# A dynamic-programming sweep rewritten without loops: both backtracking masks from one VectorE comparison a step, on a Trainium2 core

## The chip, the cores and the metric

The kernel runs on one core of one Trainium2 chip. Its time is the device time of one execution in microseconds (us). Three runs of the kernel before took 417.26, 426.25 and 1078.54 us, the median being 426.25 us. Changes of less than 2% are taken as no difference.

Five engines take part: TensorE (PE; its weight loads are listed as PEld), VectorE (DVE), ScalarE (ACT), GpSimd (POOL) and SyncE (SP), which here only issues DMAs. Each has its own instruction stream; they wait for one another through semaphores, and an instruction raises a semaphore when it is done.

## The reference

There are 4 batches of 256 tokens with 128 features. `x` is aligned to `ctx` by dynamic time warping, the aligned context is added to `x`, and then a feed-forward layer with 8 experts follows.

```python
def _dtw_cost(D):                                   # D: 256 x 256 distances
    row0 = jnp.cumsum(D[0])
    ...
        r = d_ij + jnp.minimum(jnp.minimum(up, left), diag)
    ...
def _backtrack(R, T1, T2):
    def step(carry, _):
        i, j, done = carry
        ...                                         # cd, cu, cl: R at diagonal, up, left (1e30 outside)
        choice = jnp.argmin(jnp.stack([cd, cu, cl]))
        ni = jnp.where(choice <= 1, i - 1, i)
        nj = jnp.where((choice == 0) | (choice == 2), j - 1, j)
    ...
def _align_one(small, large):
    R = _dtw_cost(_pairwise_euclidean(small, large))
    i_idx, j_idx, valid = _backtrack(R, T_small, T_large)
    expanded = jnp.zeros((T_large, d)).at[j_idx].add(small[i_idx] * valid)

x = x + tanh(g_xattn) * vmap(_align_one)(ctx, layernorm(x))
x = x + tanh(g_ffn) * ffn(layernorm(x))             # 8 experts, the best 1 to 6 of them by router and actor
```

## The kernel before

It works in five stages.

**Distances.** TensorE forms the dot products of normalised tokens and context, VectorE adds the squared norms (L618, L625) and ScalarE takes roots (L460). SP stores them as rows of `dist_dram` (L316, four DMAs, two for each half of the tokens), and reads them back skewed as lanes (`Dk`, L323, eight DMAs): a lane is a strip of 16 columns of one batch, lane c lags 2 steps behind lane c-1, and the 16 lanes of batch b lie on partitions 32b to 32b+15. The first four DMAs bring lanes 0 to 7 of each batch with all their steps, the other four bring lanes 8 to 15. Behind them in SP's queue stand the constants, the context `ctxb` and the expert weights.

**Sweep.** 288 steps; in a step each lane computes one row of its 16 columns. VectorE issues three instructions a step: the minimum of two neighbours in the row before (`mring`, L641), a shuffle that hands a lane's last column to the next lane (L643), and a scan along the row (L649: running minimum with the left neighbour, plus the distance). ScalarE brings the distances of 8 steps at a time from `Dk` to `Dring` (L463), up to four groups ahead. For every 8 steps GpSimd makes two differences (`diff`, L367 and L369) and ScalarE their signs as two fp16 mask planes `K` (L469). The first 32 steps are written out; the other 256 run in a loop of 64 steps a turn on VectorE (L655), with loops of 32 steps on ScalarE (L490) and GpSimd (L378). In the same loops ScalarE rounds the expert weights to their high parts (L498, L499) and GpSimd subtracts these for the low parts (L381, L384); GpSimd also makes the low part of the context (L376).

**Masks to block layout.** SP waits for the signs of a chunk of rows (four chunks, ending after rows 96, 192, 240 and 256), stores `K` to `mask_dram` (L337, four DMAs), waits until these have landed, and reads them back by rows of the table (L341, four DMAs). All of a chunk's issues stand behind those of the chunk before. After the last chunk TensorE transposes 32 pieces (L932). ScalarE and VectorE turn them into `up` (L510) and `notleft` (L670); GpSimd computes the exits `exit2` from them (L392, L397).

**Path.** VectorE runs eight rows of labels in each of 32 blocks (L678, L684, L686), a chain over the blocks (L704) and a loop over the rows with `exit2` (L725). TensorE gathers the context along the path (L957, L958).

**Feed-forward.** TensorE's matmuls with high and low parts set the pace to the end (L974 to L976). VectorE forms low parts of activations there (L828).

Of the kernel before, what the change touches and what calls it, by code (L numbers as in the profile page):

```python
# [29 lines left out]
LAG = 2  # L30
GROUP = 8
RING = 4 * GROUP
STEPS = 288
GROUPS = STEPS // GROUP
TURNS = STEPS // RING
# [56 lines left out]
H_IDENT, H_LABEL, H_TWICE, H_TWICE2, H_TWICE4 = 0, 128, 384, 640, 896  # L92
H_WIDTH = 1152


def build(nc, x_tok, ctx_t, ctx_blk, gates, w_gate, w_up, w_down, w_router, w_a1, b_a1, w_a2, b_a2,
# [4 lines left out]
    with ExitStack() as stack:  # L101
# [62 lines left out]
        Dring = sb("Dring", [P, RING, LANE_COLS])  # L164
        ring = sb("ring", [P, RING, LANE_COLS + 1])
        mring = sb("mring", [P, RING, LANE_COLS])
        diff = sb("diff", [P, 2, 2, GROUP, LANE_COLS])
        K = sb("K", [P, LANE_COLS, 2, STEPS + 2], F16)
# [64 lines left out]
        lanes_in = [sem(f"lanes_in_{h}") for h in range(HALVES)]  # L233
# [3 lines left out]
        diff_ready = sem("diff_ready")  # L237
        signs_ready = sem("signs_ready")
        masks_moved = sem("masks_moved")
        w_hi_ready, w_lo_ready = sem("w_hi_ready"), sem("w_lo_ready")  # L240
        masks_psum, notleft_ready, up_ready, exit_ready = map(sem, ("masks_psum", "notleft_ready", "up_ready", "exit_ready"))
        up_label_ready, upsum_ready = sem("up_label_ready"), sem("upsum_ready")
# [22 lines left out]
        def half16(t, at):  # L265
            return t[:, at:at + ROWS]
# [12 lines left out]
        def lanes_load(h, b):  # L279

            lane0, step0 = h * LANES // HALVES, h * LAG * LANES // HALVES
            src = bass.AP(dist_dram.tensor, b * ROWS * D_WIDTH + lane0 * (LANE_COLS * D_WIDTH - LAG) + SKEW + step0,
                          [[LANE_COLS * D_WIDTH - LAG, LANES // HALVES], [D_WIDTH, LANE_COLS], [1, STEPS - step0]])
            lanes = slice(b * QUAD + lane0, b * QUAD + lane0 + LANES // HALVES)
            return Dk[lanes, :, step0:STEPS], src

        def chunk_steps(chunk):

            groups_to = [0] + [-(-(end + SKEW) // GROUP) for end in CHUNK_ENDS]
            return [0 if not g else g * GROUP + 1 for g in groups_to[chunk:chunk + 2]] + [groups_to[chunk + 1]]  # L290

        def mask_store(chunk, b):

            sent, upto, _ = chunk_steps(chunk)
# [839 lines left out]
```

## Time and profile before

| what | value |
|---|---|
| runs | 417.26, 426.25, 1078.54 us |
| profiled execution, first to last instruction (span) | 416.3 us; the fastest run is 1.0 us above it |
| VectorE busy in the span | 308.4 us (74%), 1485 instructions |
| TensorE busy | 168.8 us (41%) |
| ScalarE busy | 149.9 us (36%) |
| GpSimd busy | 91.8 us (22%) |
| sweep, first scan's start to last scan's end | 36.12 to 219.22 us |

The profile comes from one execution. Its own time is not listed apart from the runs; what lies around its span is taken as the 1.0 us between the span and the fastest run. Times of rows count from the span's first instruction. Records of one engine can overlap (below, the shuffle at 62.60 starts before the minimum of 62.50 has ended), so the distance between the starts of two neighbours is what the first takes from the engine's time.

### The profile page before, as it was taken

The page shows a single profiled execution, that of the slowest core. Times are in us where ns is not written, and L with a number is a line of the kernel's source. Part 1 is how long each engine was busy: PE and PEld are TensorE (multiplying, and loading weights), DVE is VectorE, ACT ScalarE, POOL GpSimd, SP SyncE. Part 2 cuts the span into 40 slices and gives each one's busy share as a digit, 9 for nine tenths or more (in the row PEclk, how much of TensorE's full clock was granted, in tenths as well). Part 3 has the DMA queues.
Part 4 walks back from the last instruction along what each step waited for, and adds up shares of the span by engine and source line. Part 5 has one row for each costly group of instructions (what it writes and reads, how often), then busy time and mean ns, then how long its engine had stood idle before and what let it go on. Part 6 is the DMA issues. An engine that isn't in the chain of part 4 may idle for free.

```text
span 416.3 us, 4622 instructions
## 1 busy us (share of the span) xinstructions
PE 168.8 (41%) x689; PEld 111.7 (27%) x689; DVE 308.4 (74%) x1485; ACT 149.9 (36%) x302; POOL 91.8 (22%) x121
## 2 busy tenths in 40 slices
PE   6600000000000000000005301599999999999994
PEld 2400000000000000000001200265766777776762
DVE  6504789996999699969991798877585777667773
ACT  3600463332232223223610500005756555556551
POOL 4000033323132323132410250000343121002130
PEclk9855555555555555555557655599899999999996
DMA  3289950000023000022013000000000000000000
GB/s 119 77 131 105 253 151 1 0 1 2 1 33 56 2 1 1 0 40 39 1 20 28 5 0 5 1 0 0 2 1 1 2 0 0 2 25 2 1 0 25
DMA packets 22876, 11.79 MB, mean 28 GB/s; under 512 B 17644, under 2 KB 21964, under 8 KB 22732
## 3 DMA queue, kind: packets, MB, share of 16 engines
q1 hardware_dynamic: 22700, 10.96, 14.3%
q10 hardware_dynamic: 144, 0.52, 0.3%
q14 instruction: 27, 0.22, 0.2%
q8 instruction: 5, 0.08, 0.1%
HBM read 8.41 MB, written 3.02 MB: 27 GB/s over the span
## 4 chain that ended last, share of the span: by engine, by line
DVE 44%; PE 31%; issue 12%; DMA 7%; ACT 5%; SPq 0%; DVEq 0%; POOL 0%; ACTq 0%; POOLq 0%
DVE ring L649 18%; DVE ring L643 8%; PE bank L974 8%; PE bank L976 7%; PE bank L975 7%; DMA Dk<-dist_dram 5%; DVE mring L641 5%; DVE junk L704 4%; PE bank L891 3%; DVE lab L686 2%; PE bank L1054 2%; DVE lab_e L684 1%; DMA x<-x_tok 1%; DVE act L821 1%; PE bank L957 1%
## 5 line engine op out<-in xcount | busy, mean ns | idle before, releaser
L891 PE MATMUL bank<-warm_in,warm_w 128*128 128x512 f16 x69 | 23.2, 505 | 216.2 <-ACT K L469 203.5
L649 DVE TENSOR_TENSOR_SCAN ring<-mring,ring,Dring 128x16 f32<-128x16 f32 x287 | 86.3, 301 | 3.7 <-ACT Dring L463 3.6
L641 DVE TENSOR_TENSOR mring<-ring 128x16 f32<-128x16 f32 x288 | 62.5, 217 | 18.8 <-issue 8.7
L891 PEld LDWEIGHTS bank<-warm_in,warm_w 128*128 128x128 f16 x69 | 8.1, 123 | 228.8 <-issue 212.6
L821 DVE TENSOR_TENSOR act<-silu,bank 112x512 f32<-112x512 f32 x48 | 32.7, 687 | 32.8 <-ACT silu L539 32.7
L463 ACT ACTIVATE Dring<-Dk 128x128 f32 (+1 forms) x36 | 14.6, 416 | 106.6 <-DVE ring L649 81.4
L367 POOL TENSOR_TENSOR diff<-ring,mring 128x128 f32<-128x128 f32 x36 | 15.6, 433 | 144.5 <-DVE ring L649 131.9
L539 ACT ACTIVATE silu<-bank 112x512 f32<-112x512 f32 x48 | 28.6, 597 | 44.1 <-PE bank L976 44.1
L643 DVE STREAM_SHUFFLE ring<-ring 128x1 f32<-128x1 f32 x288 | 43.3, 150 | 0.5
L974 PE MATMUL bank<-xT_hi,gu_hi 128*112 128x512 f32 x96 | 40.0, 416 | 0.0
L976 PE MATMUL bank<-xT_hi,gu_lo 128*112 128x512 f32 x96 | 38.3, 399 | 0.0
L975 PE MATMUL bank<-xT_lo,gu_hi 128*112 128x512 f32 x96 | 38.1, 397 | 0.0
L469 ACT ACTIVATE K<-diff 128x128 f32 (+1 forms) x72 | 25.9, 408 | 28.8 <-POOL diff L369 28.8
L828 DVE TENSOR_TENSOR act_lo<-act,act_hi 112x512 fp32r<-112x512 f32 x40 | 32.2, 804 | 0.4 <-DVE act L821 0.2
L409 POOL TENSOR_TENSOR acc<-acc,scaled 128x512 f32<-128x512 f32 x12 | 15.4, 1285 | 75.6 <-DVE scaled L840 75.6
L545 ACT ACTIVATE act_hi<-act 112x512 fp32r<-112x512 f32 x48 | 30.0, 624 | 3.3 <-DVE act L821 3.3
L974 PE MATMUL bank<-act_hi,dn_hi 112*128 112x512 f32 x48 | 19.9, 415 | 1.4 <-ACT act_hi L545 1.4
L976 PE MATMUL bank<-act_hi,dn_lo 112*128 112x512 f32 x48 | 19.5, 406 | 0.0
L975 PE MATMUL bank<-act_lo,dn_hi 112*128 112x512 f32 x48 | 19.5, 406 | 0.0
L974 PEld LDWEIGHTS bank<-xT_hi,gu_hi 128*112 128x112 f32 x96 | 17.0, 177 | 8.4 <-issue 3.9
L976 PEld LDWEIGHTS bank<-xT_hi,gu_lo 128*112 128x112 f32 x96 | 16.9, 176 | 5.5
L975 PEld LDWEIGHTS bank<-xT_lo,gu_hi 128*112 128x112 f32 x96 | 17.1, 178 | 4.5
(145 smaller groups left out, 323.7 us busy)
## 6 DMA issues: line engine op xcount, KB each, us to landing
gu_w<-w_gate SPq DMA_DIRECT2D x1, 1344.0 KB, 23.9
gu_w<-w_up SPq DMA_DIRECT2D x1, 1344.0 KB, 28.8
dn_w<-w_down SPq DMA_DIRECT2D x1, 1344.0 KB, 21.8
dist_dram<-DT SPq DMA_DIRECT2D x4, 320.0 KB, 2.8
KT<-mask_dram SPq DMA_DIRECT2D x8, 96.0 KB, 2.4
Dk<-dist_dram SPq DMA_DIRECT2D x4, 144.0 KB
Dk<-dist_dram SPq DMA_DIRECT2D x4, 136.0 KB
mask_dram<-K SPq DMA_DIRECT2D x4, 129.0 KB, 5.3
```

The source lines that it names most:

```text
L469: nc.scalar.activation(K[:, :, plane, cols], diff[:, half, plane].rearrange("p t j -> p j t"), ACT.Sign)\
L539: nc.scalar.activation(silu[:, v % 2, :], bank[v % 2][0:SUB, :], ACT.Silu).then_inc(silu_ready, 1)
L545: nc.scalar.activation(act_hi[:, v % (2 * SUBS), :], act[:, v % 2, :], ACT.Copy).then_inc(act_hi_ready, 1)
L641: nc.vector.tensor_tensor(out=mring[:, u, :], in0=ring[:, before, 0:LANE_COLS], in1=ring[:, before, 1:LANE_COLS + 1], op=ALU.min).then_inc ...
L643: nc.vector.stream_shuffle(out=ring[:, (u + 1) % RING, 0:1], in_=ring[:, before, LANE_COLS:LANE_COLS + 1], mask=mask).then_inc(sweep, 1)
L649: nc.vector.tensor_tensor_scan(out=ring[:, u, 1:LANE_COLS + 1], data0=mring[:, u, :], data1=Dring[:, u, :], initial=halo, op0=ALU.min, op1 ...
L821: nc.vector.tensor_tensor(out=act[:, v % 2, :], in0=silu[:, v % 2, :], in1=bank[2 + v % 2][0:SUB, :], op=ALU.mult).then_inc(act_ready, 1)
L828: nc.vector.tensor_tensor(**low_operands(v)).then_inc(act_lo_ready, 1)
L891: last = mm(bank[at][:], warm_w[:], warm_in[:], start=True, stop=True)
L974: mm(dst, w_hi, a_hi, start=start, stop=False)
L975: mm(dst, w_hi, a_lo, start=False, stop=False)
L976: return mm(dst, w_lo, a_hi, start=False, stop=stop)
```

## The change

The sweep has 286 steps and is written out without loops on all engines. On VectorE a step is now: scan, one comparison that makes both mask values for the row before (`make_masks`, 2 x 16 fp32 pairs to fp16, each written straight into `K`), minimum, shuffle. A row of `ring` holds the minimum beside the scan's output, so that the comparison can read both of its operand pairs as two overlapping windows of one row. GpSimd does nothing in the sweep, and the sign instructions on ScalarE are gone.

The 16 lanes of a batch lie on every second partition of its 32. The lanes' distances are loaded in two parts by steps instead of by lanes: steps 0 to 63 of all lanes first, then the rest; both wait until all distances are stored. ScalarE's other work (context parts, weight high parts) is placed one piece behind each group of 8 steps. The low parts of context and weights are made by VectorE after the sweep. The transposed masks are copied from PSUM by ScalarE alone, one row at a time (`masks`), without `notleft` and `up`. The exits are made by TensorE with 36 matmuls by scaled identities, accumulated in four PSUM banks, from where VectorE reads them.

```diff
+LANE_GAP = QUAD // LANES
-RING = 4 * GROUP
-STEPS = 288
+RING = 8
+D_SLOTS = 4
+STEPS = ROWS + LAG * (LANES - 1)
+HALO = LANE_COLS
+ROW = 2 * LANE_COLS + 1
+FIRST_STEPS = 64
...
-        notleft = sb("notleft", [P, BLOCK, ROWS], F16)
-        up = sb("up", [P, BLOCK, ROWS], F16)
-        exit2 = sb("exit2", [P, BLOCK, ROWS], F16)
-        upsum = sb("upsum", [P, BLOCK, ROWS], F16)
+        masks = sb("masks", [P, BLOCK, 2, ROWS], F16)
...
+        def lane_rows(t, b):
+            return t[b * QUAD:(b + 1) * QUAD:LANE_GAP]
+        def lanes_load(part, b):
+            begin, end = ((0, FIRST_STEPS), (FIRST_STEPS, STEPS))[part]
+            src = bass.AP(dist_dram.tensor, b * ROWS * D_WIDTH + SKEW + begin,
+                          [[LANE_COLS * D_WIDTH - LAG, LANES], [D_WIDTH, LANE_COLS], [1, end - begin]])
+            return lane_rows(Dk, b)[:, :, begin:end], src
...
             for h in range(HALVES):
                 sp.wait_ge(dist_stored[h], 16 * BATCH // 2)
-                sp.wait_ge(cleared, 2)
-                for b in range(BATCH):
-                    sp.dma_start(*lanes_load(h, b)).then_inc(lanes_in[h], 16)
+            sp.wait_ge(cleared, 2)
+            for part in range(2):
+                for b in (0, 2, 1, 3):
+                    sp.dma_start(*lanes_load(part, b)).then_inc(lanes_in[part], 16)
...
-                sp.wait_ge(signs_ready, 2 * groups)
+                sp.wait_ge(masks_made, 1 + chunk_steps(chunk)[1])
...
-            def group_diffs(q_, group, head):
...
-            with pool.Fori(1, TURNS) as k:
...
-            nc.gpsimd.tensor_tensor(out=exit2[:], in0=upsum[:], in1=notleft[:], op=ALU.mult).then_inc(exit_ready, 1)
...
+            for g in range(GROUPS):
+                if g + D_SLOTS < GROUPS:
+                    if (g + D_SLOTS) * GROUP == FIRST_STEPS:
+                        sc.wait_ge(lanes_in[1], 16 * BATCH)
+                    sc.wait_ge(sweep, scans(GROUP * (g + 1)))
+                    dist_group(g + D_SLOTS)
+                if g == 2:
+                    sc.wait_ge(ctxb_in, 16)
...
+            for r in range(BLOCK):
+                sc.wait_ge(masks_psum, r // 2 * 2 + 2)
+                src = bank[r // 2][:].bitcast(F16)[:, r % 2 * 2 * ROWS:(r % 2 + 1) * 2 * ROWS]
+                nc.scalar.activation(masks[:, r].rearrange("p m j -> p (m j)"), src, ACT.Copy).then_inc(masks_ready, 1)
...
+            def windows(t, start, step):
+                return bass.AP(ring_at.tensor, ring_at.offset + t % RING * ROW + start,
+                               [list(ring_at.ap[0]), [step, 2], [1, LANE_COLS]])
+            def make_masks(t):
+                dst = bass.AP(K_at.tensor, K_at.offset + t,
+                              [list(K_at.ap[0]), [STEPS + 2, 2], [2 * (STEPS + 1), LANE_COLS]])
+                nc.vector.tensor_tensor(out=dst, in0=windows(t, HALO, 1), in1=windows(t, 0, HALO), op=ALU.is_ge)\
+                    .then_inc(masks_made, 1)
+            for t in range(STEPS):
+                if t % GROUP == 0:
+                    dve.wait_ge(dring_ready, t // GROUP + 1)
+                if t:
+                    dve.wait_ge(sweep, scans(t) + 1)
...
+                scan_row(t)
+                if t:
+                    make_masks(t - 1)
+                if t < STEPS - 1:
+                    dve.wait_ge(sweep, scans(t + 1))
+                    min_row(t + 1)
+                    pass_halo(t)
...
+            dve.wait_ge(ctx_hi_ready, 1)
+            nc.vector.tensor_tensor(out=ctxb[:], in0=ctxb[:], in1=ctx_part[:].bitcast(F32), op=ALU.subtract).then_inc(ctx_low, 1)
+            for e in range(EXPERTS):
+                dve.wait_ge(w_hi_ready, 2 * (e + 1))
+                nc.vector.tensor_tensor(out=gu_lo[:, e], in0=gu_w[:, e], in1=gu_hi[:, e].bitcast(F32), op=ALU.subtract)\
+                    .then_inc(w_lo_ready, 1)
+                nc.vector.tensor_tensor(out=dn_lo[:, e], in0=dn_w[:, e], in1=dn_hi[:, e].bitcast(F32), op=ALU.subtract)\
+                    .then_inc(w_lo_ready, 1)
...
-                link(nc.vector.tensor_tensor_reduce(out=junk[:], in0=within[:, r, :], in1=exit2[:, r, :], scale=1.0,
+                exits = bank[4 + r // 2][:, r % 2 * ROWS:(r % 2 + 1) * ROWS]
+                link(nc.vector.tensor_tensor_reduce(out=junk[:], in0=within[:, r, :], in1=exits, scale=1.0,
...
+            for pr in range(BLOCK // 2):
+                mm(bank[4 + pr][:], c16[0:1, H_ONES:H_ONES + P],
+                   c16[0:1, H_ROW:H_ROW + ROWS].unsqueeze(1).to_broadcast([1, 2, ROWS]), start=True, stop=False)
+                for r in range(2 * pr, 2 * pr + 2):
+                    for h in range(HALVES):
+                        at = r % 2 * ROWS + h * P
+                        for plane, scaled_ident in enumerate((c16[:, H_BARRED:H_BARRED + P], c16[:, H_MINUS:H_MINUS + P])):
+                            last = mm(bank[4 + pr][:, at:at + P], mask_tokens(plane, h, r), scaled_ident, start=False,
+                                      stop=(r % 2, h, plane) == (1, 1, 1))
+                last.then_inc(exit_ready, 1)
```

## Rows read from the trace of the kernel before

**Rows 1.** The chain that ended last: shares of the span by engine.

```profile
DVE 44%; PE 31%; issue 12%; DMA 7%; ACT 5%; SPq 0%; DVEq 0%; POOL 0%; ACTq 0%; POOLq 0%
```

**Rows 2.** Timeline of VectorE, a quiet step, with first and last scan (start, duration in us).

```profile
36.12 0.25 DVE L649 TENSOR_TENSOR_SCAN ring<-mring,c,Dring 128x16 f32<-128x16 f32 x1 [15.98 <-ACT Dring L463]
...
62.50 0.17 DVE L641 TENSOR_TENSOR mring<-ring 128x16 f32<-128x16 f32 x1
...
62.60 0.15 DVE L643 STREAM_SHUFFLE ring<-ring 128x1 f32<-128x1 f32 x1
62.70 0.25 DVE L649 TENSOR_TENSOR_SCAN ring<-mring,ring,Dring 128x16 f32<-128x16 f32 x1
62.99 0.18 DVE L641 TENSOR_TENSOR mring<-ring 128x16 f32<-128x16 f32 x1
...
218.97 0.25 DVE L649 TENSOR_TENSOR_SCAN ring<-mring,ring,Dring 128x16 f32<-128x16 f32 x1
```

**Rows 3.** Timeline, all engines: a scan beside a GpSimd subtraction, and a loop turn.

```profile
64.53 1.60 POOL L381 TENSOR_TENSOR gu_lo<-gu_w,gu_hi  x1 [4.10 <-ACT dn_hi L499]
...
64.69 1.49 DVE L649 TENSOR_TENSOR_SCAN ring<-mring,ring,Dring 128x16 f32<-128x16 f32 x1
...
99.31 0.17 DVE L641 TENSOR_TENSOR mring<-ring 128x16 f32<-128x16 f32 x1 [2.91 <-issue]
```

**Rows 4.** Groups by line: busy us, mean ns of one, idle before.

```profile
L463 ACT ACTIVATE Dring<-Dk 128x128 f32 (+1 forms) x36 | 14.6, 416 | 106.6 <-DVE ring L649 81.4 <-DMA Dk<-dist_dram 25.1
...
L704 DVE SCALAR_TENSOR_TENSOR junk<-c,entry,block_map 4x256 f32<-4x256 f16 x23 | 10.9, 473 | 0.9
...
L704 DVE SCALAR_TENSOR_TENSOR junk<-c,entry,bank 4x256 f32<-4x256 f16 x8 | 3.7, 468 | 1.4 <-PE bank L939 0.7
...
L448 ACT ACTIVATE sq_junk<-xn 128x128 f32<-128x128 f32 x8 | 2.5, 309 | 0.5
```

**Rows 5.** One line's instructions: ns min/median/max of the VectorE subtraction L828.

```profile
L828 DVE TENSOR_TENSOR act_lo<-act,act_hi x40: 684/684/1171, 317.1 to 407.5; 112x512 fp32r<-112x512 f32 x40
```

**Rows 6.** The chain in order of time, at the store of the distances.

```profile
20.40 3.31 DMA dist_dram<-DT
```

**Rows 7.** Timeline, SP's issues of the lane loads; ScalarE waiting for the second half.

```profile
20.96 4.23 SPq L323 DMA_DIRECT2D Dk<-dist_dram  x8
...
46.07 0.63 ACT L463 ACTIVATE Dring<-Dk 128x128 f32<-128x128 f32 x2 [9.77 <-DMA Dk<-dist_dram]
```

**Rows 8.** DMA issues: KB each, median us from issue to landing.

```profile
KT<-mask_dram SPq DMA_DIRECT2D x8, 96.0 KB, 2.4
...
mask_dram<-K SPq DMA_DIRECT2D x4, 129.0 KB, 5.3
```

**Rows 9.** Timeline, from the third chunk's stores to the first label step.

```profile
212.31 2.42 SPq L337 DMA_DIRECT2D mask_dram<-K  x4
218.99 2.03 SPq L341 DMA_DIRECT2D KT<-mask_dram  x4
221.06 2.10 SPq L337 DMA_DIRECT2D mask_dram<-K  x4
...
230.65 3.21 PE L932 MATMUL bank<-c,KT 128*128 128x128 f16 x32 [4.31 <-issue]
...
232.01 0.29 DVE L678 TENSOR_TENSOR lab_t<-lab,up 128x256 f16<-128x256 f16 x1
```

**Rows 10.** Timeline, label steps, one of them beside GpSimd's first sum for the exits.

```profile
234.99 0.29 DVE L678 TENSOR_TENSOR lab_t<-lab,up 128x256 f16<-128x256 f16 x1
...
236.37 0.29 DVE L678 TENSOR_TENSOR lab_t<-lab,up 128x256 f16<-128x256 f16 x1
...
236.51 4.05 POOL L392 TENSOR_TENSOR upsum<-upsum,c 128x2048 f16<-128x2048 f16 x1 [16.34 <-ACT upsum L512]
...
236.91 3.80 DVE L684 TENSOR_TENSOR lab_e<-lab_t,lab 128x256 f16<-128x256 f16 x1
...
250.28 0.70 DVE L686 TENSOR_TENSOR_SCAN lab<-notleft,lab_e 128x256 f16<-128x256 f16 x1
```

More of the change, by code:

```diff
@@ L232, in build @@
         dist_stored = [sem(f"dist_stored_{h}") for h in range(HALVES)]
-        lanes_in = [sem(f"lanes_in_{h}") for h in range(HALVES)]
+        lanes_in = [sem("lanes_in_first"), sem("lanes_in_rest")]
         masks_stored = sem("masks_stored")
@@ L485, in _, with dist_group @@
-            nc.scalar.activation(pick[:], c32[0:2 * EXPERTS, C_PICK:C_PICK + EXPERTS].unsqueeze(2)
-                                 .to_broadcast([2 * EXPERTS, EXPERTS, P]), ACT.Copy).then_inc(pick_ready, 1)
-            sc.wait_ge(gate_psum, 1)
-            nc.scalar.activation(tg[:], bank[1][:, 0:2], ACT.Tanh).then_inc(gate_ready, 1)
-            sc.wait_ge(cleared, 3)
-            with sc.Fori(0, TURNS - 1) as k:
-                for s in range(4):
-                    sc.wait_ge(sweep, k * (12 * GROUP) + 3 * GROUP * (s + 1))
-                    dist_group(s, bass.ds(k * RING + (RING + s * GROUP), GROUP))
-                    sc.wait_ge(diff_ready, k * 8 + 2 * (s + 1))
-                    sign_group(s % 2, bass.ds(k * RING + (s * GROUP + 1), GROUP), bass.ds(k * RING + (s * GROUP + 2), GROUP))
-                sc.wait_ge(weights_in, 48)
-                nc.scalar.activation(gu_hi[:, bass.ds(k, 1)], gu_w[:, bass.ds(k, 1)], ACT.Copy).then_inc(w_hi_ready, 1)
-                nc.scalar.activation(dn_hi[:, bass.ds(k, 1)], dn_w[:, bass.ds(k, 1)], ACT.Copy).then_inc(w_hi_ready, 1)
+            def dist_group(g):
+                steps = slice(g * GROUP, min((g + 1) * GROUP, STEPS))
+                count = steps.stop - steps.start
+                first = g % D_SLOTS * GROUP
+                nc.scalar.activation(Dring[:, first:first + count, :].rearrange("p t j -> p j t"), Dk[:, :, steps], ACT.Copy)\
+                    .then_inc(dring_ready, 1)
@@ L653, in _ @@
-            for u in range(RING):
-                sweep_step(u, 3 * u, u // GROUP, True)
-            with dve.Fori(0, (TURNS - 1) // 2) as k:
-                for turn in range(1, 3):
-                    for u in range(RING):
-                        sweep_step(u, k * (6 * RING) + (3 * RING * turn + 3 * u), k * 8 + (4 * turn + u // GROUP), False)
-            dve.wait_ge(w_lo_ready, 2 * EXPERTS)
+            idle = QUAD - 1
+            halo_from = [i - LANE_GAP if i >= LANE_GAP else idle for i in range(QUAD)]
@@ new lines, in _, with scan_row @@
+            ring_at, K_at = ring[:], K[:]
+            def windows(t, start, step):
+                return bass.AP(ring_at.tensor, ring_at.offset + t % RING * ROW + start,
+                               [list(ring_at.ap[0]), [step, 2], [1, LANE_COLS]])
+            def scan_row(t):
+                row = ring[:, t % RING]
+                nc.vector.tensor_tensor_scan(
+                    out=row[:, HALO + 1:ROW], data0=row[:, 0:LANE_COLS], data1=Dring[:, t % (D_SLOTS * GROUP), :],
+                    initial=row[:, HALO:HALO + 1] if t else c32[:, C_FIRST:C_FIRST + 1],
+                    op0=ALU.min, op1=ALU.add).then_inc(sweep, 1)
@@ new lines, in min_row, with pass_halo @@
+            def min_row(t):
+                before = ring[:, (t - 1) % RING]
+                nc.vector.tensor_tensor(out=ring[:, t % RING, 0:LANE_COLS], in0=before[:, HALO:ROW - 1],
+                                        in1=before[:, HALO + 1:ROW], op=ALU.min).then_inc(sweep, 1)
+            def pass_halo(t):
+                nc.vector.stream_shuffle(out=ring[:, (t + LAG) % RING, HALO:HALO + 1], in_=ring[:, t % RING, ROW - 1:ROW],
+                                         mask=halo_from).then_inc(sweep, 1)
@@ L960, in _ @@
                         last.then_inc(attn_psum, 1)
[L961 removed]
+            warm_up(14, 3)
             def turn_tokens(h):
```

202 lines of the change are left out of this document (66 added, 136 removed).

## The prediction

> **What bounds the kernel now.** I read the chain of waits first. VectorE ends last for 44% of the span, TensorE for 31%, "issue" for 12% and DMA for 7% [rows 1]: a VectorE part, then a TensorE part, which the change leaves as it is. The timeline of VectorE says where the first part goes. The sweep runs from 36.12 to 218.97 + 0.25 = 219.22 us, 183.1 us for 288 steps, 0.636 us each. Yet a quiet step, scan start to scan start at 62.70 and before, takes 0.10 (minimum to shuffle) + 0.10 (shuffle to scan) + 0.29 (scan to minimum) = 0.495 us [rows 2]. The quiet pace for 287 distances is 142.1 us, so 41 us are something else. The timeline of all engines shows what: a scan of 0.25 us takes 1.49 us beside a GpSimd subtraction, and at a loop turn the minimum starts after 2.91 us in which VectorE waited for nothing but its own code [rows 3]. Ahead of the sweep VectorE is idle for 15.98 us, waiting for distances [rows 2]. Behind it the same picture returns: a label instruction of about 0.3 us lasts 3.80 us beside GpSimd's sum for the exits [rows 10].
>
> **The change, part by part, on the 416.3 us span.**
>
> *Start of the sweep.* Before, the eight lane loads were issued from 20.96 over 4.23 us, 0.53 each [rows 7]. After, the first of them waits for the last store, which lands at 20.40 + 3.31 = 23.71 [rows 6]; four issues take it to 25.8. What lands then is 64 steps of all lanes in pieces of 256 bytes, 64 KB a DMA. Loads of masks, 96 KB a DMA in pieces of 192 bytes, land 2.4 us after issue; stores of masks, 129 KB in pieces of about 250 bytes, 5.3 us [rows 8]. I take 3.5: a load, but into 16 lanes, as those stores leave 16 lanes. With 0.42 for ScalarE's first group [rows 4] the sweep starts at 29.7, 6.4 us earlier. Bounds: 27.5 with 1.3 us to landing; at the other end the pace of before. There the 8 loads, 16 x 16 pieces for each of 4 batches or 1024 in all by the code, were in only at 46.07, 25.1 us after the first issue [rows 7]. The new first part alone has 1024 pieces, shorter ones; if their number counts, it is in at 23.7 + 25.1 = 48.8: start 49.2.
>
> *A step.* Removed: nothing of the three old instructions. Added: a comparison of 2 x 16 pairs between scan and minimum. The chain minimum, scan, minimum is as it was, 0.21 + 0.29 us, and excludes a gain per quiet step. The question is whether the comparison fits into the 0.29 us in which the minimum waits for the scan. A minimum of 16 records 0.17 us but gives way to the shuffle after 0.10 [rows 2]; from it to a subtraction of 512 (0.684 [rows 5]) an element costs (0.684 - 0.175) / 496 = 0.00103 us, so the comparison should hold the engine for 0.10 + 0.016 = 0.117 us. If the scan, too, gives way 0.075 us before its record ends, it starts 0.175 after the scan, and 0.175 + 0.117 = 0.292: it fits. Nothing in the trace shows an instruction behind a scan that doesn't wait for it. So the upper end is a scan that gives way only at its end: 0.25 + 0.117 = 0.367, 0.08 us a step more, 23 us. The results go out as single fp16 values far apart; ScalarE's copy into separated places takes 416 ns for 128 elements, its plain square 309 [rows 4], 0.8 ns an element or 0.027 us for 32. I take 0.505 a step, 0.01 above quiet, nearer to the fitting end because all short VectorE instructions in sight give way early.
>
> *Stalls.* GpSimd does nothing until the path is done, so every one of its collisions goes; loop turns go too. The sweep becomes 285 x 0.505 + 0.25 = 144.2 us instead of 183.1, and ends at 173.9. What is late next could be ScalarE: it now waits for the context behind its third group, and groups 7 and up are queued behind that wait. Step 56 comes 28 us after the start, at 58; the context stands in SP's queue right behind the lanes and constants, and those lanes were in by 46.07 even at the old pace. The second lane part is needed at step 64, at 62: covered likewise. A group costs ScalarE 0.42 us plus at most one other piece, against 4 us of steps. I cost both at nothing; without that cover VectorE would stand still for the difference.
>
> *End of the sweep to the first label.* Before: 219.22 to 232.01, 12.8 us. Signs no longer need GpSimd and ScalarE, but SP's queue decides. The third chunk's stores were issued at 212.31 and its loads from 218.99 to 221.02, and the last stores stood right behind them at 221.06 [rows 9]. After, that chunk is complete 14 steps ahead of the end, about 6.7 us, its loads again take SP to 2 us past the end, and from the last stores the way is the old one, 232.01 - 221.06 = 10.95: 13.0 us. In this gap VectorE makes the low parts. By the line above, 672 elements hold it for 0.77 us, 384 for 0.48, 1024 for 1.13: 8 x 1.25 + 1.13 = 11.1, with the last comparison and the label set-up 12.4 us. That just fits; its cover is 0.6 us, and each us beyond would cost a us. I take 13.0, bounds 12 and 15.
>
> *Labels.* Eight steps took 232.01 to 250.98, 19.0 us; an undisturbed one takes 236.37 - 234.99 = 1.38 [rows 10]. ScalarE's copy of a row's masks keeps ahead at half of that. 8 x 1.38 = 11.0, 8.0 us less. TensorE's 36 exit matmuls follow the 32 transposes, which took 3.21 us [rows 9]; at that pace they end some 4 us into the labels and the block-map matmuls behind them wait for nothing. VectorE then reads exits from PSUM: the same instruction takes 468 ns from a bank and 473 from SBUF [rows 4], so nothing.
>
> *Rest.* 250.98 to 416.3, 165.3 us, unchanged.
>
> Sum: 29.7 + 144.2 + 13.0 + 11.0 + 165.3 = 363.2 us of span, 53 below before. Around the span lay 1.0 us (fastest run 417.26 against 416.3), so 364 us. The median of the runs shown, 426.25, stands 9 us higher; I take that for scatter of the runs, not for part of the kernel.
>
> **A rule against it.** The shuffle starts 0.10 us after a minimum that records 0.17 [rows 2], so here a short instruction doesn't wait for the end of the one in front. The Trainium skill ("VectorE: DVE Perf Modes", section "The DRAIN you can't avoid") says that the next operation does not start until the pipe has emptied, and advises to minimise the number of operations. For minimum and shuffle the trace disagrees; behind a scan no row decides.
>
> **The rivals.**
> (1) *The comparison is not hidden.* If it starts only at the scan's end the step is 0.575 us: 386. If the minimum must in turn wait for the whole of its 0.19 us record, 0.25 + 0.19 + 0.21 = 0.65 a step, plus 0.155 over quiet, 44 us: 405. Against: the overlaps in [rows 2]; for: no row behind a scan. The rule above would give the 405. Chance 0.16 together, 0.11 for 386 and 0.05 for 405.
> (2) *The first lane load is slow*, sweep from 49.2: 364 + 19.5 = 383. For: as many pieces as all the old loads together; against: mask loads of still shorter pieces [rows 8]. Chance 0.10. The Trainium skill ("DMA: Bandwidth & Descriptors", section "Specifications") says that below 512 bytes the engines read, modify and write; the 2.4 us of the mask loads show no such cost that matters here.
> (3) *The change doesn't do what it says: code without loops still stalls for code.* If a new stretch costs a loop turn's 2.91 us [rows 3] every 64 steps, four of them make 12 us: 376. Against: the first 32 steps and the inside of a turn are written out already and run at the quiet pace. Chance 0.07.
> (4) *Slower than before: the scattered fp16 writes.* Place: the comparison in each step. Price: 53 us are saved, so it decides from 53 / 286 = 0.185 us a step beyond the gap, that is a comparison holding VectorE for 0.30 us, 32 writes at 6 ns more each. With 10 ns each the step is 0.78 and the time 445. ScalarE's 0.8 ns [rows 4] speaks against it, no VectorE row for it. Chance 0.03.
>
> **How the numbers follow.** Forecast 0.64: 364 us, within its own bounds 357 to 373. Rivals 0.16, 0.10, 0.07, 0.03. The range runs from 356 to 390, which takes in the forecast's low bounds and all rivals but the 405 and the 445. A measurement here tells about 2%, 8.5 us, from no change. Faster by over 2% is all but (4) and a part of the 405: 0.95; within 2%: 0.02; slower 0.03.
>
> **What would show it.** In the profile after: no GpSimd in the sweep, scan starts 0.50 us apart without a break, the comparison starting less than 0.2 us behind its scan (right) or at 0.25 or later with the minimum beyond 0.29 (rival 1); first scan near 30; first label 13 us behind the last scan, with VectorE's low parts ending just before; label steps 1.38 apart; the rest of the page shifted by 53 us. Breaks at regular numbers of steps would be rival 3, a comparison of 0.3 us or more rival 4. Wrong altogether would be the prediction if ScalarE's groups come late, which VectorE's waits for `Dring` would show.

## The result, and the profile after

The changed kernel takes 367.19 us (median of 4 runs, 365.26 to 368.18), the kernel before 421.75 us (median of 4, of which three are the runs known beforehand). The ratio of 0.884, with a 95% interval of 0.878 to 0.890, compares runs in the chip's faster state alone, so it is not the quotient of these two medians. The forecast was 364 us, and the mechanism of the forecast is what the trace shows. The profiled execution took 366.2 us for a span of 363.9.

| stretch of the span, us | before | forecast | after |
|---|---|---|---|
| start to first scan | 36.12 | 29.7 | 28.24 |
| first scan to last scan's end | 183.1 | 144.2 | 146.8 |
| last scan's end to first label step | 12.8 | 13.0 | 13.9 |
| eight label steps | 19.0 | 11.0 | 11.0 |
| rest | 165.3 | 165.3 | 164.0 |
| sum | 416.3 | 363.2 | 363.9 |

The page of the kernel after begins with its span and has, in its fourth part, the chain that ended last by engine; then a group by line (busy us, mean ns of one, idle before).

```profile
span 363.9 us, 3955 instructions
...
DVE 53%; PE 35%; ACT 4%; issue 4%; DMA 3%; SPq 1%; DVEq 0%; ACTq 0%
...
L623 DVE TENSOR_TENSOR K<-ring 128x32 f16<-128x32 f32 x286 | 79.5, 279 | 0.0
...
```

Against [rows 1], "issue" has fallen from 12% to 4% and DMA from 7% to 3%; VectorE and TensorE have the larger shares of a shorter span. The group line holds a trap. The new comparison (L623) records 79.5 us of busy time, the largest sum in the sweep, yet the sweep became 36 us shorter with it. Records overlap, so a sum of records is not a sum of costs. The starts of neighbours in the timeline give the costs (start, duration in us; in brackets the idle time before and who ended it):

```profile
23.04 5.27 SPq L330 DMA_DIRECT2D Dk<-dist_dram  x8
27.79 1.06 ACT L432 ACTIVATE Dring<-Dk 128x128 f32<-128x128 f32 x4 [7.81 <-DMA Dk<-dist_dram]
28.24 0.25 DVE L603 TENSOR_TENSOR_SCAN ring<-ring,c,Dring 128x16 f32<-128x16 f32 x1 [8.75 <-ACT Dring L432]
...
60.10 0.25 DVE L603 TENSOR_TENSOR_SCAN ring<-ring,Dring 128x16 f32<-128x16 f32 x1
60.27 0.28 DVE L623 TENSOR_TENSOR K<-ring 128x32 f16<-128x32 f32 x1
60.39 0.18 DVE L611 TENSOR_TENSOR ring<-ring 128x16 f32<-128x16 f32 x1
60.49 0.15 DVE L616 STREAM_SHUFFLE ring<-ring 128x1 f32<-128x1 f32 x1
60.61 0.25 DVE L603 TENSOR_TENSOR_SCAN ring<-ring,Dring 128x16 f32<-128x16 f32 x1
...
61.18 0.25 DVE L603 TENSOR_TENSOR_SCAN ring<-ring,Dring 128x16 f32<-128x16 f32 x1
...
175.21 2.01 SPq L347 DMA_DIRECT2D KT<-mask_dram  x4
177.27 2.58 SPq L343 DMA_DIRECT2D mask_dram<-K  x4
...
188.92 0.29 DVE L659 TENSOR_TENSOR lab_t<-lab,masks 128x256 f16<-128x256 f16 x1 [2.17 <-ACT masks L474]
190.30 0.29 DVE L659 TENSOR_TENSOR lab_t<-lab,masks 128x256 f16<-128x256 f16 x1
...
217.49 2.12 PE L868 MATMUL bank<-warm_in,warm_w 128*128 128x512 f16 x9
```

Read from the top: the first lanes are in 4.75 us after the first issue (27.79 - 23.04), where before the second half of the lanes came 25.1 us after its first issue [rows 7] and the first scan waited until 36.12 [rows 2]. A step is 0.51 us (60.10 to 60.61; 0.506 in the median), against 0.495 for a quiet one before [rows 2], and it is like this through the sweep but for one thing: the first scan of each group of eight steps comes 0.57 us after its predecessor (60.61 to 61.18). Around the end of the sweep SP's queue runs as in [rows 9], loads and then the last stores; VectorE is ready for the labels at about 186.8 and waits 2.17 us for masks. The label steps are 1.38 us apart (188.92 to 190.30), all eight of them, where one had lasted 4 us longer in [rows 10].

### The profile page after: what moved, and what is told of

Read it like the earlier page. It is cut to its first block, busy times and chain, and to the rows that moved or that the text cites. A ratio compares the mean times of both kernels' runs of the same rounds, so it can differ in the third digit from the quotient of the medians.

```text
span 363.9 us, 3955 instructions
## 1 busy us (share of the span) xinstructions
PE 173.6 (48%) x725; PEld 114.3 (31%) x725; DVE 295.8 (81%) x1774; ACT 122.3 (34%) x233; POOL 32.4 (9%) x29
## 4 chain that ended last, share of the span: by engine, by line
DVE 53%; PE 35%; ACT 4%; issue 4%; DMA 3%; SPq 1%; DVEq 0%; ACTq 0%
DVE ring L603 18%; DVE K L623 12%; DVE ring L616 11%; PE bank L964 9%; PE bank L966 8%; PE bank L965 8%; DVE junk L679 4%; PE bank L868 3%; PE bank L1044 2%; DVE lab L661 1%; DMA x<-x_tok 1%; PE bank L947 1%; DVE act L798 1%; PE bank L948 1%; DMA dist_dram<-DT 1%
## 5 line engine op out<-in xcount | busy, mean ns | idle before, releaser
L868 PE MATMUL bank<-warm_in,warm_w 128*128 128x512 f16 x69 | 21.3, 472 | 171.1 <-DVE K L623 158.4
L623 DVE TENSOR_TENSOR K<-ring 128x32 f16<-128x32 f32 x286 | 79.5, 279 | 0.0
L603 DVE TENSOR_TENSOR_SCAN ring<-ring,Dring 128x16 f32<-128x16 f32 x285 | 71.6, 251 | 1.3
L432 ACT ACTIVATE Dring<-Dk 128x128 f32<-128x128 f32 (+1 forms) x36 | 14.3, 414 | 111.8 <-DVE ring L603 103.9
L611 DVE TENSOR_TENSOR ring<-ring 128x16 f32<-128x16 f32 x285 | 50.2, 176 | 0.0
L365 POOL MEMSET actor<- 32x1024 f32 x1 | 0.9, 942 | 225.1 <-DVE x L711 225.1
```

What stands on the lines that cost most here:

```text
L603: nc.vector.tensor_tensor_scan(out=row[:, HALO + 1:ROW], data0=row[:, 0:LANE_COLS], data1=Dring[:, t % (D_SLOTS * GROUP), :], initial=row[ ...
L611: nc.vector.tensor_tensor(out=ring[:, t % RING, 0:LANE_COLS], in0=before[:, HALO:ROW - 1], in1=before[:, HALO + 1:ROW], op=ALU.min).then_i ...
L623: nc.vector.tensor_tensor(out=dst, in0=windows(t, HALO, 1), in1=windows(t, 0, HALO), op=ALU.is_ge)\
L868: last = mm(bank[at][:], warm_w[:], warm_in[:], start=True, stop=True)
```

## The experiments

The first four ask what is in a step and in the stalls, the next four take one part of the change each, and the last four look at the two places where the forecast was a little low. Spans are compared with the 363.9 us of the changed kernel unless said otherwise; each edit is made in the changed kernel except in the eighth. The first eight ran once each, so they are read by stretches of their traces; the last four ran six times each.

**1. The comparison in one step of eight only.** It leaves the masks out in seven steps of eight, with `K` set to zero by GpSimd at the start.

```diff
+            nc.gpsimd.memset(K[:], 0.0).then_inc(cleared, 1)
...
+                if t % GROUP != GROUP - 1 and t != STEPS - 1:
+                    return
```

> The comparison is left out in 7 of 8 steps (the masks then hold zeros there, so the path is another one; every later instruction keeps its size). Theory (the comparison is hidden in the wait of the minimum for the scan): a step falls only from 0.507 to the quiet 0.495 us of the kernel before, the span by 3 to 4 us to about 360. Rival (the comparison has become part of what paces the step, 0.115 us of engine time): a step falls to about 0.39, the span by 30 us to about 334.

The run took 371.46 us, the span 368.5, so it became longer. The timeline shows both the reason and the answer:

```profile
5.34 7.75 POOL L364 MEMSET K<- 128x9184 f16 x1
...
7.86 5.26 DVE L558 TENSOR_SCALAR var<-mv 128x8 f32<-128x8 f32 x1
...
60.25 0.25 DVE L603 TENSOR_TENSOR_SCAN ring<-ring,Dring 128x16 f32<-128x16 f32 x1
60.53 0.17 DVE L611 TENSOR_TENSOR ring<-ring 128x16 f32<-128x16 f32 x1
...
60.74 0.25 DVE L603 TENSOR_TENSOR_SCAN ring<-ring,Dring 128x16 f32<-128x16 f32 x1
```

The added memset runs on GpSimd beside the norms, and a VectorE instruction on 8 elements lasts 5.26 us until the memset ends (both at 13.1). The first scan comes at 34.45, 6.2 us late: a flaw of this experiment, not of the comparison. The sweep itself takes 144.5 us (34.45 to 178.98) instead of 146.8, and a step 0.49 to 0.50 instead of 0.50 to 0.51. Without a comparison the minimum still starts 0.285 us behind its scan (the median), with it 0.286. So the comparison lies in a gap that exists anyway, and all of them together cost some 2 us.

**2. Two comparisons a step.** The second writes the same values into a spare tile, apart like the first.

```diff
...
+                nc.vector.tensor_tensor(out=dst2, in0=windows(t, HALO, 1), in1=windows(t, 0, HALO), op=ALU.is_ge)\
+                    .then_inc(second, 1)
```

> A second comparison of the same size is made in every step, into a separate scattered buffer. Theory (the first just fills the gap between scan and minimum, so nothing is left): each more costs its whole engine time, 0.115 us a step, 33 us, span about 397. Rival (the gap still has room, or short instructions pass freely): under 5 us more.

404.01 us, span 401.7; the sweep takes 186.1 us, 39.3 more. One step in the timeline:

```profile
60.11 0.25 DVE L605 TENSOR_TENSOR_SCAN ring<-ring,Dring 128x16 f32<-128x16 f32 x1
60.28 0.28 DVE L629 TENSOR_TENSOR K<-ring 128x32 f16<-128x32 f32 x1
60.36 0.33 DVE L631 TENSOR_TENSOR K<-ring 128x32 f16<-128x32 f32 x1
60.47 0.24 DVE L613 TENSOR_TENSOR ring<-ring 128x16 f32<-128x16 f32 x1
60.56 0.21 DVE L618 STREAM_SHUFFLE ring<-ring 128x1 f32<-128x1 f32 x1
60.76 0.25 DVE L605 TENSOR_TENSOR_SCAN ring<-ring,Dring 128x16 f32<-128x16 f32 x1
```

The minimum now starts 0.36 us behind the scan instead of 0.29, and the scan behind it 0.20 us after the shuffle instead of 0.12: 0.138 us a step in all, a little more than one comparison's share of 0.115. Only half of it arises at the minimum, where the gap is full. The other half stands behind the shuffle, and the records of minimum and shuffle are 0.06 us longer there (0.24 and 0.21). The second comparison, too, writes its results far apart, so this run does not tell how much of the price is its hold and how much its writes; a second one with results side by side was not run. That bounds the luck of the change: one instruction is nearly free, a second one like it is not.

**3. The same comparison with its results side by side.** `K` stays zero, so the masks are left out; the GpSimd memset of experiment 1 is in this kernel too.

```diff
-                dst = bass.AP(K_at.tensor, K_at.offset + t,
-                              [list(K_at.ap[0]), [STEPS + 2, 2], [2 * (STEPS + 1), LANE_COLS]])
+                dst = dense[:, t % 64]
...
```

> The comparison writes its 32 results side by side into a small buffer instead of one by one into the mask planes (the masks then hold zeros, so the path is another one). Theory (the scattered writes lengthen the record, 0.28 us, but not the time that the engine is held): the record falls to about 0.19 us, the step stays within 0.01 of 0.507, the span within 3 us of 364. Rival (the scattered writes hold the engine): the step falls towards 0.495 and the minimum starts earlier behind the comparison.

370.29 us; the start is late as in experiment 1 (34.52), the sweep takes 144.5 us.

```profile
60.25 0.25 DVE L604 TENSOR_TENSOR_SCAN ring<-ring,Dring 128x16 f32<-128x16 f32 x1
60.42 0.17 DVE L623 TENSOR_TENSOR dense<-ring 128x32 f16<-128x32 f32 x1
60.54 0.17 DVE L612 TENSOR_TENSOR ring<-ring 128x16 f32<-128x16 f32 x1
```

The comparison's record falls from 0.28 to 0.17 us, but the minimum starts 0.12 us behind it as before. Writing far apart lengthens the record by 0.11 us and the step by less than 0.01 (0.506 against 0.497 in the median, all of it between the shuffle and the next scan). That is also all that the comparison costs: with one in every step the sweep takes here the 144.5 us that it took in experiment 1 with one in eight. Rival 4 of the prediction rested on these writes; here is its whole price.

**4. The low parts back on GpSimd, beside the sweep.** The block of 17 subtractions goes to GpSimd unchanged; VectorE waits for it before the labels.

```diff
...
+                nc.gpsimd.tensor_tensor(out=gu_lo[:, e], in0=gu_w[:, e], in1=gu_hi[:, e].bitcast(F32), op=ALU.subtract)\
+                    .then_inc(w_lo_ready, 1)
...
-                nc.vector.tensor_tensor(out=gu_lo[:, e], in0=gu_w[:, e], in1=gu_hi[:, e].bitcast(F32), op=ALU.subtract)\
-                    .then_inc(w_lo_ready, 1)
...
```

> The low parts of context and weights are made by GpSimd inside the sweep again, instead of by VectorE behind it. Theory (a VectorE instruction beside a GpSimd subtraction stands still for most of it): 8 pairs cost about 2 us each and the context 2, some 18 us more sweep, and nothing comes back behind the sweep because SP's chain of mask transfers decides the first label: span about 382. Rival (the collisions of the kernel before came from its differences of ring rows, and VectorE's 11 us of low parts now delay the labels): span 364 or less.

386.72 us, span 384.8; the sweep takes 166.1 us, 19.3 more.

```profile
80.50 1.66 DVE L611 TENSOR_TENSOR_SCAN ring<-ring,Dring 128x16 f32<-128x16 f32 x1
80.52 1.60 POOL L368 TENSOR_TENSOR gu_lo<-gu_w,gu_hi 128x672 fp32r<-128x672 f32 x1 [36.28 <-ACT dn_hi L474]
82.08 1.03 POOL L370 TENSOR_TENSOR dn_lo<-dn_w,dn_hi 112x384 fp32r<-112x384 f32 x1
82.20 0.94 DVE L619 TENSOR_TENSOR ring<-ring 128x16 f32<-128x16 f32 x1
```

The scan and the minimum that run beside a GpSimd subtraction end with it, the scan at 82.16, the minimum at 83.14. This does not hold for every instruction: the comparison between them starts at 82.09, as the second subtraction does, and takes its usual 0.27 us. Nine steps of the sweep are 2.67 us long, 2.16 too much each, and 9 x 2.16 = 19.4 is the whole difference. The other reading is as useful: with no low parts behind the sweep the first label still comes 13.8 us after the last scan. The labels wait for masks, and the low parts on VectorE do lie beside that wait for nothing.

**5. The lanes on adjacent partitions again**, the loads still in two parts by steps.

```diff
-LANE_GAP = QUAD // LANES
+LANE_GAP = 1
...
```

> The 16 lanes of a batch lie on 16 neighbouring partitions again, as in the kernel before; the two loads by steps stay. Theory A (the spread over every second partition is what made the lane loads fast): the first part lands later by the share that it gained, sweep from about 33 instead of 28.2, and the second part and the weights behind it later too. Theory B (loading the first 64 steps first is what counts): sweep from 28.2 to 29, nothing else moves.

366.81 us; the first scan at 28.49 instead of 28.24. Counted from the first issue of the lane loads, which in this run came at 23.63, it is 4.9 us instead of 5.2. The spread decides nothing for the start. What it does can be read in the stretches from 28 to 36 us, where the second part of the lanes and then weights are loaded (columns: busy us and count of PE, PEld, DVE, ACT, POOL; granted clock, DMA share, GB/s). The kernel after:

```profile
28.00:32.00 4.00, 0.00 (x0) 0.00 (x0) 3.72 (x36) 0.85 (x4) 0.00 (x0) 0.50 1.08 235
32.00:36.00 4.00, 0.00 (x0) 0.00 (x0) 3.96 (x41) 0.42 (x1) 0.00 (x0) 0.50 1.04 394
```

With adjacent lanes:

```profile
28.00:32.00 4.00, 0.00 (x0) 0.00 (x0) 3.48 (x34) 1.06 (x4) 0.00 (x0) 0.50 1.16 117
32.00:36.00 4.00, 0.00 (x0) 0.00 (x0) 3.96 (x39) 0.42 (x1) 0.00 (x0) 0.50 1.08 183
```

The DMA engines are busy throughout in both, but move half as much. The second part's loads take 6.6 us to land instead of 4.2, and nobody waits for them. The Trainium skill ("SBUF — State Buffer", section "Door 1: The DMA port swizzle") says that DMA bandwidth depends on how many of 16 ports the partitions reach, and that the port follows from partition bits that 16 adjacent partitions change only in part; 117 against 235 GB/s agrees in direction. The first part's loads, 64 KB each, show nothing of it: they land 2.7 us after issue here and 2.6 in the changed kernel.

**6. Every second partition, but loads by halves of lanes**, as before the change; the waits go with the halves.

```diff
-            begin, end = ((0, FIRST_STEPS), (FIRST_STEPS, STEPS))[part]
+            lane0, step0 = part * LANES // HALVES, part * LAG * LANES // HALVES
...
+            for g in range(D_SLOTS):
+                if g == 2:
+                    sc.wait_ge(lanes_in[1], 16 * BATCH)
```

> The lanes stay on every second partition, but the loads bring lanes 0 to 7 with all steps first and lanes 8 to 15 behind, as in the kernel before. Theory A (spread): the first half lands in about 5 us, sweep from about 29 to 30, the second half in time for step 16 (at about 37), hardly a wait. Theory B (steps first): the first half needs 12 us as before, sweep from about 36, and a wait at step 16 as before.

368.46 us; the first scan at 30.11.

```profile
21.88 5.72 SPq L331 DMA_DIRECT2D Dk<-dist_dram  x8
...
29.66 0.63 ACT L433 ACTIVATE Dring<-Dk 128x128 f32<-128x128 f32 x2 [10.84 <-DMA Dk<-dist_dram]
...
35.84 0.85 ACT L433 ACTIVATE Dring<-Dk 128x128 f32<-128x128 f32 x3 [5.55 <-DMA Dk<-dist_dram]
```

The first half is in 7.8 us after the first issue (4.75 in the changed kernel) and the second at 35.84, where before it was 46.07 [rows 7]; no scan waited for it. The stores in front ended 1.2 us sooner in this run than in the changed kernel, so the loads are better compared from their first issue to the first scan: 5.2 us with both edits, 4.9 with the loads by steps alone, 8.2 with the spread alone, 15.2 before ([rows 7], [rows 2]). The two are cures of one delay; the loads by steps need no help, the spread alone leaves 3 us. Loads of half the lanes into adjacent partitions, the pair that stood before, were not run again by themselves; before's trace is their only witness, and there the loads were also issued ahead of the last store's landing (20.96 against 23.71 [rows 6]), which no run took apart.

**7. GpSimd back beside the labels**: two sums of 2048 elements that nobody reads, started when all masks are there.

```diff
+            for turn in range(2):
+                pool.wait_ge(masks_ready, BLOCK)
+                nc.gpsimd.tensor_tensor(out=spare_out[:], in0=masks[:, :, 0], in1=masks[:, :, 1], op=ALU.add).then_inc(spare_done, 1)
...
```

> Two GpSimd sums over 2048 fp16 elements, of the size of the old exit sums, run during the label steps into a buffer that nobody reads. Theory (the 8 us gained in the labels were GpSimd's two collisions): the labels take about 18 to 19 us instead of 11.0, span about 371. Rival (the gain came from the masks being made by ScalarE alone, without VectorE's part in it): the labels stay near 11 to 12 us, span 364 to 365.

374.0 us, span 371.8; the label steps take 18.6 us instead of 11.0, which is nearly what they took before the change.

```profile
192.24 8.44 POOL L368 TENSOR_TENSOR spare_out<-masks 128x2048 f16<-128x2048 f16 x2 [186.84 <-ACT masks L480]
192.25 4.59 DVE L667 TENSOR_TENSOR_SCAN lab<-masks,lab_e 128x256 f16<-128x256 f16 x1
196.88 3.95 DVE L665 TENSOR_TENSOR lab_t<-lab,masks 128x256 f16<-128x256 f16 x1
```

Two instructions of 0.70 and 0.29 us take 4.59 and 3.95; the two sums took 8.44 together. The exits' move to TensorE gains its 8 us here and not by any speed of its own.

**8. The kernel before, its three sweep loops written out.** Nothing else is changed, so GpSimd still works beside the sweep; spans stand against 416.3.

```diff
-            with pool.Fori(1, TURNS) as k:
+            for k in range(1, TURNS):
...
-            with dve.Fori(0, (TURNS - 1) // 2) as k:
+            for k in range((TURNS - 1) // 2):
```

> The kernel before with its three loops written out and nothing else changed. Theory (loop turns cost VectorE 2.9 us each, three of them in the trace, and the rest of the lost 41 us is GpSimd and late distances): sweep about 9 us shorter, 174, span about 407. Rival (the loops, with their register work, cost most of it): sweep near 150, span near 383.

407.97 us, span 405.8; the sweep runs from 35.50 to 209.44, 173.9 us instead of 183.1.

```profile
35.50 0.25 DVE L649 TENSOR_TENSOR_SCAN ring<-mring,c,Dring 128x16 f32<-128x16 f32 x1 [15.62 <-ACT Dring L463]
...
209.19 0.25 DVE L649 TENSOR_TENSOR_SCAN ring<-mring,ring,Dring 128x16 f32<-128x16 f32 x1
```

The loops alone cost 9.2 us, a quarter of what the sweep gained; three breaks like the 2.91 us of [rows 3] make 8.7 of it. The longer straight code brought no break of that kind, but the first step of a group takes 0.565 us in it (the median), where in the loop it took 0.496. Experiment 11 returns to this.

**9. The changed kernel once more**, timed beside the next three.

> The changed kernel itself, unchanged, as the measure for the three that follow: span 363.9, run 366 to 368 us.

366.95 us (365.92 to 368.51), ratio 0.884 with an interval of 0.881 to 0.887, span 364.6. It confirms the result, and its trace explains the last row of the table above. The first nine warm-up matmuls behind the path:

```profile
217.06 3.85 PE L868 MATMUL bank<-warm_in,warm_w 128*128 128x512 f16 x9
```

In the first profile of the same kernel they took 2.12 us. In windows of 12 us from there the granted clock was:

```profile
216.50:228.50 12.00, 12.00 (x45) 7.95 (x46) 9.03 (x35) 0.00 (x0) 0.00 (x0) 0.83 0.00 0
```

against 1.00 in the first profile, and 0.82 in the kernel before. Ahead of it TensorE had done the same work in all three, some 5.5 us of matmuls in 17 us at 0.50, which is 1.2 of 2.4 GHz. The 1.3 us that the rest seems to gain are therefore scatter between executions; the rest of this run takes 165.3 us, as before the change.

**10. The third chunk of masks ends 16 rows sooner**, so that its loads are through SP's queue before the sweep ends.

```diff
-CHUNK_ENDS = [96, 192, 240, 256]
+CHUNK_ENDS = [96, 192, 224, 256]
```

> The third chunk of masks ends after row 224 instead of 240, so that SP has finished its stores and loads before the sweep ends. Theory (the queue behind the third chunk holds the last stores back, 175.2 to 177.3 in the changed kernel): the last stores follow the last comparison at once and the first label comes 2 us earlier, where VectorE's low parts (done at 186.8) take over; span about 362. Rival (the larger last chunk takes longer to move by as much, or the low parts already decide): no change.

365.74 us (363.49 to 367.4), ratio 0.881, interval 0.877 to 0.885.

```profile
174.35 2.58 SPq L343 DMA_DIRECT2D mask_dram<-K  x4
...
186.08 0.30 DVE L659 TENSOR_TENSOR lab_t<-lab,masks 128x256 f16<-128x256 f16 x1 [0.40 <-ACT masks L474]
```

The last stores leave 0.4 us behind the sweep (its end 173.98) instead of 2.2, and the first label comes 12.1 us behind it instead of 13.9 and 13.1 in the two profiles of the changed kernel. The median moves by 1.2 us, and the intervals overlap, so of the 1 to 2 us only the trace speaks. VectorE then waits only 0.40 us for masks: the low parts now just fit, as the prediction had put it for the changed kernel.

**11. The wait for distances moved from the first scan of a group to the comparison in front of it**, which waits for nothing else.

```diff
-                if t % GROUP == 0:
-                    dve.wait_ge(dring_ready, t // GROUP + 1)
+                if t == 0:
+                    dve.wait_ge(dring_ready, 1)
...
+                if t % GROUP == GROUP - 1 and t < STEPS - 1:
+                    dve.wait_ge(dring_ready, t // GROUP + 2)
```

> The wait for a new group of distances stands in front of the comparison of the step before instead of in front of the scan, which has a wait of its own. Theory (two waits on one scan cost the 0.07 us by which every eighth step is longer): all 286 steps take 0.507, the sweep is 35 x 0.07 = 2.4 us shorter, span about 361.5. Rival (the longer step comes from ScalarE's copy of distances or from code loading): the 0.07 us stays at every eighth step.

364.37 us (361.64 to 367.07), ratio 0.877, interval 0.873 to 0.881. Every step, those at a group's start too, is now 0.50 or 0.51 us. The scan at 61.82 is the first of a group:

```profile
61.31 0.25 DVE L603 TENSOR_TENSOR_SCAN ring<-ring,Dring 128x16 f32<-128x16 f32 x1
61.82 0.25 DVE L603 TENSOR_TENSOR_SCAN ring<-ring,Dring 128x16 f32<-128x16 f32 x1
```

The sweep takes 144.5 us (29.42 to 173.87), 2.4 less: 35 group starts of 0.07 us, gone. Nothing was late in either kernel; the distances were there each time. In the medians the gain is 2.6 us (0.7%), and the two intervals just touch, so the trace carries this reading, and experiment 12 repeats it.

Two waits on one scan cost 0.07 us here, but not everywhere. Ahead of each of these 35 scans the changed kernel's trace has a semaphore instruction of VectorE's sequencer (DVEq); with the wait moved it has none:

```profile
L630 DVEq EVENT_SEMAPHORE  x35: 21/21/21, 32.3 to 172.2; - x35
```

In the kernel before, the first scan of a group has the same two waits. Where its sweep is written out, in the first 32 steps, the step to such a scan takes 0.56 us:

```profile
39.60 0.25 DVE L649 TENSOR_TENSOR_SCAN ring<-mring,ring,Dring 128x16 f32<-128x16 f32 x1
40.16 0.25 DVE L649 TENSOR_TENSOR_SCAN ring<-mring,ring,Dring 128x16 f32<-128x16 f32 x1
```

In its loop it takes 0.496 (the scan at 62.70 in [rows 2] is one), and there register instructions stand ahead of the scans:

```profile
L647 DVEq ALU_OP  x256: 40/40/52, 55.9 to 218.8; - x128
```

So the price belongs to two waits in written-out code. Whether the order of the two waits matters was not tested.

**12. Both of these.**

> Both edits together. Theory: the gains add, 4.4 us, span about 359.5, about 1.2% below the changed kernel. Rival (one of them has no effect): 361.5 to 362, or no change.

363.61 us (362.77 to 364.58), ratio 0.876, interval 0.873 to 0.879, span 360.4. It is 0.9% below the changed kernel timed beside it, whose interval was 0.881 to 0.887, and the best version here. The two intervals lie apart, but the gain is under the 2% that counts as a difference.

```profile
185.71 0.29 DVE L661 TENSOR_TENSOR lab_t<-lab,masks 128x256 f16<-128x256 f16 x1 [1.02 <-ACT masks L474]
```

This first label comes 12.7 us behind the sweep's end at 173.00. The sweep's gain is kept whole (144.4 us), that of the chunk only in part.

## Why the prediction was right

**Start of the sweep.** Forecast 29.7, measured 28.24. The row it was nearest to, the mask loads, was the right one, and 3.5 us to landing was high: the first part's loads took 2.6. How near the sum came is in part luck, since the first scan of kernels that are alike up to there came at 27.12 to 29.42, as the stores in front landed sooner or later. Rival 2, the slow load, did not come: the 1024 pieces of the first part were in 4.75 us after the first issue, so the number of pieces did not carry the 25.1 us. What did is answered in part by experiments 5 and 6: the old way of loading and the old places together. The prediction had credited the loading alone, and experiment 5 shows that it is enough.

**A step.** Forecast 0.505 us, measured 0.506 without the group starts. The two estimates behind it held: the comparison starts 0.17 us behind a scan that records 0.25 (0.175 was expected), and the minimum 0.12 us behind the comparison (0.117). Experiments 1 and 2 show that this is a gap with room for one comparison, so rival 1 is false for a measured reason. (Its 386 us should have been 384, 364 plus 285 x 0.07.) The comparison's record was 0.28 us where the prediction worked with 0.19; experiment 3 puts the difference down to the writes far apart and shows that they hardly hold the engine, which settles rival 4. (That rival's 445 us does not follow from its terms: 32 writes at 10 ns each on top of a full gap make a step of 0.815 and 452.) The Trainium skill ("VectorE: DVE Perf Modes", section "The DRAIN you can't avoid") was weighed in the prediction with its sentence on the emptied pipe alone. The section goes on to say that an operation that is not held starts earlier; read whole it agrees with the 0.17 us, and the prediction had drawn the rule too sharply. Nor was it so that nothing in the trace before shows an instruction behind a scan that doesn't wait for it. One stands behind the last scan, which starts at 218.97 [rows 2]:

```profile
219.19 0.06 DVE L662 MEMSET lab<- 128x2 f16 x1
```

It starts 0.22 us behind the scan, just before the scan's record ends. The loop's end and another wait stand between them, so it gave no more than an upper bound, between the two values that the prediction weighed.

**The mis-sized term.** The prediction counted 285 equal steps. Each first step of a group, where the scan has two waits, takes 0.57 to 0.58: 35 x 0.07 = 2.4 us, nearly the whole of 146.8 - 144.2. The prediction asked only who would be late, found nobody, and costed the wait at nothing; experiment 11 shows that it has a price though nobody is late. Its quiet step could not show that price. It was read in the loop, at the first scan of a group, where the same two waits cost nothing; the change takes the loop away. The 32 steps that the kernel before has written out did show it (0.56 us).

**Stalls.** That GpSimd's collisions and the loop turns would go was right, and each now has its size: 9.2 us for the loops (experiment 8), 19.3 us for the low parts (experiment 4). The sweep fell by 36.3 us although a step grew by 0.01 to 0.02. In experiment 8's trace the sweep stands 31 us above the quiet pace: 16 of them lie in the eight steps beside GpSimd's low parts of the weights, 2.3 in the wait for the second half of the lanes, the rest for the most part in steps beside GpSimd's differences and the context's low part. No run took these apart. ScalarE was never late: in the list of waits VectorE waits for distances once, and that is the start.

```profile
DVE ring L603 <- ACT Dring L432: 8.8, 1, 8.8
```

Rival 3, stalls of straight code, did not appear in the changed kernel or in experiment 8.

**End of the sweep to the first label.** Forecast 13.0, measured 13.9 and, in the second profile, 13.1. SP's queue decides, as said: loads until 177.2, stores right behind them, and 11.65 us on to the label (10.95 before). The low parts were ready 2.17 us ahead of the masks, where 0.6 was forecast as their cover; experiment 4 shows that they cost nothing there.

**Labels.** Forecast 11.0, measured 11.0; experiment 7 shows the cause by putting GpSimd back. TensorE's exits end at about 197 us, inside the labels, and reading them from PSUM costs 414 ns against 419 before.

**Rest and what lies around.** The rest is unchanged, apart from the clock in one stretch. The four runs lie 2.2 to 2.3 us above their spans, not 1.0, and later runs of the kernel before 1.8 to 1.9 above theirs; the 1.0 had set one run against the span of another execution. Of the 3.2 us between 364 and 367.2 this is 1.3, the span 0.7, and the rest is that the median run was 1 us longer than the profiled one. That the two sums of spans differ by only 0.7 us is luck in part: the stages miss by -1.5, +2.6, +0.9 and -1.3 us, and these cancel.

## What to carry to other kernels

On a latency-bound chain of short instructions, look at the distances between starts, not at the records: an independent instruction of the right size can fit into the gap in which a dependent one waits, and here only the first did. Take the second engine off before making the first one's code shorter: here two GpSimd subtractions of 2.6 us cost VectorE 2.16 us each time, and moving them to a stretch in which VectorE waits for a transfer was free. In written-out code, put a wait that is always satisfied on an instruction that has no other, and when a loop is written out, look for such pairs of waits.

## What the runs showed of the hardware

- In written-out code a VectorE scan with two waits, one of them long satisfied, starts 0.07 us later than one with a single wait (35 of them 2.4 us). The satisfied wait on a neighbour without one costs nothing that shows, and the same two waits in a loop cost nothing either (0.496 us a step against 0.565).
- A GpSimd memset, which reads no tensor, held a VectorE instruction on 8 elements until its end, for 5.26 us, as GpSimd's subtractions and sums hold scans, minima and label steps. The statistics of the norms, which ran beside the same memset, took their usual 1.64 us.
- 32 results of 2 bytes written far apart lengthen a record from 0.17 to 0.28 us and delay the next instruction by less than 0.01 us.
- Two profiles of one kernel, with the same work ahead, had granted clocks of 1.00 and 0.83 in one stretch of 12 us: 1.7 us of matmul time for nothing in the code.
